# A graph kernel: count blocks turned straight into columns in front of the matrix, and waits ahead of the compares

## The diff under test

`C` becomes the part behind 3,136 new columns of a larger tile `turned_c`, and the turned blocks are written from the tile's first column on, so that no turned block reaches counts that are still to be read. TensorE transposes straight from `C`; the staging copies and their semaphore are gone. VectorE evicts 14 of 25 pieces instead of 10, ScalarE 11 instead of 15. The last block uses its 53 rows alone, in the iterations too. TensorE's loop over blocks is unrolled. In the edge loop the waits for `rel_loaded`, `cst_made[0]` and `cst_made[1]` move from behind to ahead of the second, third and fourth compare. The memory for GpSimd's DMA descriptors is set to 8,192 bytes.

```diff
+AHEAD = -(-PITCH // 16) * 16
-        C = sb("C", [P, CCOLS], BF16)
+        turned_c = sb("turned_c", [P, AHEAD + CCOLS], BF16)
+        C = turned_c[:, AHEAD:]
-        SPLIT = [(0, 5), (5, 10), (10, 18), (18, HI)]
-        TD = 2 * 5
+        SPLIT = [(0, 7), (7, 14), (14, 20), (20, HI)]
+        TD = 2 * 7
         def turned_cols(w, lo, n):
-            return C[:, bass.ds(w * PITCH + lo, n)]
+            return turned_c[:, bass.ds(w * PITCH + lo, n)]
...
-            def onehots_p(i, s, loads):
-                dve.wait_ge(rel_loaded[s], loads)
+            def onehots_p(i, s):
...
             def add_count(i, u, base):
-                dve.wait_ge(cst_made[u], i + 1)
...
                     beside_gather(n[1])
+                    dve.wait_ge(rel_loaded[1 - s], loads)
                     onehots_c(i + 1, 1 - s, 1)
-                    onehots_p(i + 1, 1 - s, loads)
+                    onehots_p(i + 1, 1 - s)
...
                     beside_gather(n[2])
+                if later(i, 1):
+                    dve.wait_ge(cst_made[0], i)
+                if ahead:
                     onehots_c(i + 1, 1 - s, 2)
                 if later(i, 1):
                     add_count(i - 1, 0, base[1])
                 if ahead:
                     beside_gather(n[3])
+                if later(i, 1):
+                    dve.wait_ge(cst_made[1], i)
+                if ahead:
                     onehots_c(i + 1, 1 - s, 3)
...
-            def copy_block(w, s, k):
-                if later(w, 2):
-                    dve.wait_ge(turned, w - 1)
-                if k < P:
-                    V.memset(stage[s][:, k * HI:P * HI], 0.0)
-                V.tensor_copy(stage[s][:, 0:k * HI], C[:, bass.ds(w * (P * HI), k * HI)]).then_inc(staged, 1)
...
-            def turn(w, s):
-                pe.wait_ge(staged, w + 1)
-                if later(w, 2):
+            def turn(w):
+                s = 4 * (w % 2)
+                rows = min(P, NODES - w * P)
+                if w >= 2:
                     pe.wait_ge(turn_a, w - 1)
                     pe.wait_ge(turn_d, w - 1)
-                v = stage[w % 2 if isinstance(w, int) else s].rearrange("p (t a) -> p t a", a=HI)
+                v = C[:, w * P * HI:(w * P + rows) * HI].rearrange("p (t a) -> p t a", a=HI)
...
-                        last = T.matmul(banks[n][:, o:o + 3 * FEAT], C[:, b * PITCH + m * P:b * PITCH + (m + 1) * P],
-                                        y3[tp][:, b, :, :].rearrange("p k f -> p (k f)"),
+                        k = P if b < BLOCKS - 1 else LASTN
+                        last = T.matmul(banks[n][:, o:o + 3 * FEAT], turned_c[0:k, b * PITCH + m * P:b * PITCH + (m + 1) * P],
+                                        y3[tp][0:k, b, :, :].rearrange("p k f -> p (k f)"),
...
-    nc = bacc.Bacc("TRN2", target_bir_lowering=False, num_devices=1)
+    nc = bacc.Bacc("TRN2", target_bir_lowering=False, num_devices=1, dynamic_dma_scratch_size=8192)
```

More of the change, by code:

```diff
@@ L43 @@
 PITCH = -(-NODES // 8) * 8
-assert (BLOCKS - 1) * PITCH + BLOCKS * P <= CCOLS
+AHEAD = -(-PITCH // 16) * 16
+assert all((w + 1) * PITCH <= AHEAD + w * P * HI for w in range(BLOCKS))
 SCANS = CHUNKS
@@ L230, in build @@
         s_x1pad, s_x1, s_res, s_out, s_out2 = sem("s_x1pad"), sem("s_x1"), sem("s_res"), sem("s_out"), sem("s_out2")
-        staged, turned, turn_a, turn_d = sem("staged"), sem("turned"), sem("turn_a"), sem("turn_d")
+        turned, turn_a, turn_d = sem("turned"), sem("turn_a"), sem("turn_d")
+        s_front = sem("s_front")
         m_done, m_read = sem("m_done"), sem("m_read")
@@ L643, in _, with turn_out @@
             act.wait_ge(edges_done, 1)
-            def turn_out(w, s):
+            def turn_out(w, s, k=P):
                 act.wait_ge(turned, w + 1)
@@ L648, in turn_out @@
                     lo, hi = SPLIT[f][0] * P, min(SPLIT[f][1] * P, NODES)
-                    ins = A.activation(turned_cols(w, lo, hi - lo), bankb[4 * s + f][:, 0:hi - lo], ACT.Copy)
+                    ins = A.activation(turned_cols(w, lo, hi - lo)[0:k], bankb[4 * s + f][0:k, 0:hi - lo], ACT.Copy)
                 ins.then_inc(turn_a, 1)
@@ L660, in _ @@
                     turn_out(4 * m + u, u % 2)
-            turn_out(BLOCKS - 1, 0)
+            turn_out(BLOCKS - 1, 0, LASTN)
             act.wait_ge(flag2_set, 1)
@@ L688, in _ @@
             V.memset(x_sb[:, BLOCKS - 1, :], 0.0).then_inc(s_pads, 1)
+            V.memset(turned_c[:, NODES:AHEAD], 0.0).then_inc(s_front, 1)
             V.memset(eps, EPS).then_inc(s_h3one, 1)
@@ L908, in edges @@
             def edges():
-                onehots_p(0, 0, 16)
+                dve.wait_ge(rel_loaded[0], 16)
+                onehots_p(0, 0)
                 for j in range(TILES):
@@ L922, in edges @@
                 for u in range(2):
+                    dve.wait_ge(cst_made[u], BATCHES)
                     add_count(BATCHES - 1, u, base[1 + u])
@@ L986, in _, with turn_out @@
             V.memset(x1[:, BLOCKS - 1, :], 0.0).then_inc(s_x1pad, 1)
-            def copy_block(w, s, k):
-                if later(w, 2):
-                    dve.wait_ge(turned, w - 1)
-                if k < P:
-                    V.memset(stage[s][:, k * HI:P * HI], 0.0)
-                V.tensor_copy(stage[s][:, 0:k * HI], C[:, bass.ds(w * (P * HI), k * HI)]).then_inc(staged, 1)
-            def turn_out(w, s):
-                dve.wait_ge(turned, w + 1)
[L999 to L1006, removed]
+            def turn_out(w, s, k=P):
+                dve.wait_ge(turned, w + 1)
+                V.tensor_copy(turned_cols(w, 0, TD * P)[0:k].rearrange("p (f n) -> p f n", f=2),
+                              psum_b[0:k, 4 * s:4 * s + 2, 0:TD * P // 2]).then_inc(turn_d, 1)
             V.tensor_scalar(deg, DEG, 1.0, None, ALU.max).then_inc(dmx, 1)
-            copy_block(0, 0, P)
-            copy_block(1, 1, P)
             dve.wait_ge(m_done, 1)
@@ L1022, in _ @@
             turn_out(0, 0)
-            copy_block(2, 0, P)
             link(V.tensor_tensor(x1, x1, tmpf, ALU.add))
@@ L1026, in _ @@
             turn_out(1, 1)
-            copy_block(3, 1, P)
             link(V.scalar_tensor_tensor(out=ah, in0=wide(stats[:, 0, :]), scalar=-1.0 / FEAT, in1=x1, op0=ALU.mult, op1=ALU.add))
@@ L1030, in _ @@
             turn_out(2, 0)
-            copy_block(4, 0, P)
             link(V.tensor_reduce(stats[:, 0, :], tmpf, AX.X, ALU.add))
@@ L1034, in _ @@
             turn_out(3, 1)
-            copy_block(5, 1, P)
             dve.wait_ge(sdd, 1)
@@ L1040, in _ @@
             turn_out(4, 0)
-            copy_block(6, 0, P)
             link(V.tensor_scalar(ah, ah, 0.0, None, ALU.max))
@@ L1045, in _ @@
             turn_out(5, 1)
-            copy_block(7, 1, P)
             turn_out(6, 0)
-            copy_block(8, 0, P)
             turn_out(7, 1)
-            with dve.Fori(2, BLOCKS // 4 - 1) as m:
+            with dve.Fori(2, BLOCKS // 4) as m:
                 for u in range(4):
[L1052 to L1057, removed]
+                    turn_out(4 * m + u, u % 2)
+            turn_out(BLOCKS - 1, 0, LASTN)
             dve.wait_ge(turn_d, BLOCKS)
@@ L1060, in _ @@
             dve.wait_ge(y_set, 1)
+            dve.wait_ge(turn_a, BLOCKS)
             V.memset(maxima, 0.0).then_inc(scanned, 1)
@@ L1105, in _ @@
                         dve.wait_ge(scanned, at + 1)
-                        V.tensor_tensor(maxima, maxima, C[:, bass.ds(at * SCAN, SCAN)], ALU.max).then_inc(scanned, 1)
+                        V.tensor_tensor(maxima, maxima, turned_c[:, bass.ds(at * SCAN, SCAN)], ALU.max).then_inc(scanned, 1)
             dve.wait_ge(scanned, (ITERS - 2) * SCANS + 1)
@@ L1335, in _ @@
             pe.wait_ge(edges_done, 1)
-            def turn(w, s):
-                pe.wait_ge(staged, w + 1)
-                if later(w, 2):
+            def turn(w):
+                s = 4 * (w % 2)
+                rows = min(P, NODES - w * P)
+                if w >= 2:
                     pe.wait_ge(turn_a, w - 1)
                     pe.wait_ge(turn_d, w - 1)
-                v = stage[w % 2 if isinstance(w, int) else s].rearrange("p (t a) -> p t a", a=HI)
+                v = C[:, w * P * HI:(w * P + rows) * HI].rearrange("p (t a) -> p t a", a=HI)
                 for f, (lo, hi) in enumerate(SPLIT):
                     for a in range(lo, hi):
-                        last = T.transpose(bankb[4 * s + f][:, (a - lo) * P:(a - lo + 1) * P], v[:, :, a], identb[:, :])
+                        last = T.transpose(bankb[s + f][0:rows, (a - lo) * P:(a - lo + 1) * P], v[:, :, a], identb[:, :])
                 last.then_inc(turned, 1)
@@ L1354, in _ @@
             last.then_inc(m_done, 1)
-            turn(0, 0)
+            turn(0)
             pe.wait_ge(dmx, 1)
             pe.wait_ge(m_read, 1)
[L1358 to L1363, removed]
+            for w in range(1, BLOCKS):
+                turn(w)
+            pe.wait_ge(s_front, 1)
             pe.wait_ge(turn_a, BLOCKS)
```

## The computation

```python
# layer 0: edge MLP, summed by destination
msg = jnp.concatenate([x_i, x_j - x_i], axis=-1)      # 64 features per edge
h = relu(msg @ W1 + b1); h = relu(h @ W2 + b2); h = relu(h @ W3 + b3)
x = x + segment_sum(h @ W4 + b4, dst) / max(cnt, 1)
# layer 1: ten iterations of a normalised propagation over the same edges
h = relu(layernorm(x)); out = h
for _ in range(10):
    out = segment_sum(w[:, None] * out[col], row) * 0.9 + h * 0.1
x = x + out / gamma
```

## Where the time went without the edit

| what | value |
|---|---|
| time, median of 3 runs | 1407.41 us (1406.98 to 1411.55) |
| profiled execution | 1406.6 us, span 1404.7 us |
| mean granted TensorE clock | 0.988 |
| busy PE / DVE / ACT / POOL | 83% / 73% / 40% / 59% |
| chain that ended last, by line | POOL gathers 44%, issue 27%, iterations' matmuls 19%, transposes 2%, staging copies 1% |

### Its profile

The page is one execution under the profiler, slowest core; times in us unless marked ns, Lnnn a source line. Parts: engine busy times, 40 slices in busy tenths (PEclk is TensorE's granted clock), DMA queues, the critical chain, the costliest instruction groups (busy, mean ns, idle before and its releaser), DMA issues.

```text
span 1404.7 us, 44224 instructions
## 1 busy us (share of the span) xinstructions
PE 1167.0 (83%) x13946; PEld 906.8 (65%) x13946; DVE 1023.5 (73%) x2683; ACT 566.2 (40%) x1077; POOL 822.9 (59%) x819
## 2 busy tenths in 40 slices
PE   5898877787778777887788777877787889999998
PEld 3565555555555555555555555555557789999998
DVE  8777777777777777777777777777775856676764
ACT  4654444444444444445444444444443720000000
POOL 8777777777777777777777777777770400000000
PEclk8899999999999999999999999999998999999999
DMA  5522222222222222222222222222221000000000
GB/s 126 112 55 48 50 50 50 48 50 50 49 49 49 50 50 49 49 50 50 49 48 50 50 49 49 50 50 50 48 46 13 0 2 3 3 3 3 3 3 14
DMA packets 132514, 58.68 MB, mean 42 GB/s; under 512 B 99776, under 2 KB 118919, under 8 KB 132306
## 3 DMA queue, kind: packets, MB, share of 16 engines
q1 hardware_dynamic: 106518, 31.43, 10.2%
q0 software_dynamic: 25088, 25.74, 10.0%
q10 hardware_dynamic: 844, 0.54, 0.2%
HBM read 51.92 MB, written 3.86 MB: 40 GB/s over the span
## 4 chain that ended last, share of the span: by engine, by line
POOL 44%; issue 27%; PE 23%; DVE 3%; ACT 1%; DMA 1%; POOLq 0%; SPq 0%; DVEq 0%; ACTq 0%
POOL work L480 44%; PE psum L1372 19%; PE psum L1347 2%; DVE work L995 1%; PE psum L1353 0%; DVE C L999 0%; PE psum L1201 0%; DMA dcol_d<-work 0%; DVE sT L765 0%; PE psum L1244 0%; PE psum L1275 0%; DMA work<-q_tab,idx 0%; POOLq L488 0%; ACT C L649 0%; ACT C L558 0%
## 5 line engine op out<-in xcount | busy, mean ns | idle before, releaser
L480 POOL DMA_INDIRECT work<-q_tab,idx x784 | 781.1, 996 | 240.8 <-issue 238.2
L833 DVE TENSOR_SCALAR work<-iota_c,key 128x500 bf16<-128x500 f16 x784 | 274.9, 351 | 227.9 <-DMA work<-q_tab,idx 215.8
L607 ACT ACTIVATE work<-psum 128x500 bf16<-128x500 f32 x392 | 230.2, 587 | 270.6 <-DVE C L858 245.5
L1213 PE MATMUL psum<-work 128*128 128x128 f32 x784 | 140.1, 301 | 169.3 <-DMA work<-q_tab,idx 169.3
L1372 PE MATMUL psum<-sT,C 128*128 128x96 bf16 x6250 | 265.8, 206 | 1.9 <-ACT C L649 1.9
L1372 PEld LDWEIGHTS psum<-sT,C 128*128 128x128 bf16 x6250 | 265.7, 98 | 2.0 <-ACT C L649 2.0
L1275 PE MATMUL psum<-work 128*128 128x500 bf16 x784 | 239.3, 373 | 0.0
L1213 PEld LDWEIGHTS psum<-work 128*128 128x128 f32 x784 | 102.6, 190 | 206.1 <-DMA work<-q_tab,idx 204.8
L1244 PE MATMUL psum<-w3s,work 128*128 128x64 f32 x1568 | 197.6, 269 | 0.0
L1244 PEld LDWEIGHTS psum<-w3s,work 128*128 128x128 f32 x1568 | 192.6, 193 | 2.6 <-issue 0.3
L858 DVE TENSOR_TENSOR C<-work,C 128x500 bf16 x392 | 165.5, 422 | 10.0 <-ACT work L607 6.9
(11 more groups left out here) (158 smaller groups left out, 994.2 us busy)
## 6 DMA issues: line engine op xcount, KB each, us to landing
work<-rel_d SPq DMA_DIRECT2D x196, 96.0 KB
work<-q_tab,idx POOLq DMA_INDIRECT x784
work<-p_tab SPq DMA_DIRECT2D x392, 12.0 KB
idx<-idx_d SPq DMA_DIRECT2D x196, 2.0 KB, 1.6
sT<-C SPq DMA_DIRECT2D x1, 1000.0 KB, 10.6
C<-C SPq DMA_DIRECT2D x1, 800.0 KB, 13.0
p_tab<-work SPq DMA_DIRECT2D x1, 768.0 KB, 5.5
q_tab<-work SPq DMA_DIRECT2D x1, 512.0 KB, 4.2
```

The source lines that it names most:

```text
L480: G.indirect_dma_start(out=gat[:, q, j % 2, j // 2, :], out_offset=None, in_=q_tab, in_offset=bass.IndirectOffsetOnAxis(ap=idx[:, q, j:j + ...
L607: A.activation(cst[:, u, :], CP[u][:, 0:PCOLS], ACT.Copy).then_inc(cst_made[u], 1)
L833: made = V.tensor_scalar(ohC[:, s, j, :], iota_c[:, :], kcol[:, j:j + 1], None, ALU.is_equal)
L1213: last = T.matmul(bank[:, c * P:(c + 1) * P], gat[:, q, c, :, :].rearrange("p u f -> p (u f)"), ident, start=start and c == 0, stop=not st ...
```

## Expected

The prediction took GpSimd's gathers to bound the edge loop and TensorE's own pace to rule the changed turning stage. 1,407.4 - 38 - 11 gave about 1,358 us; it predicted 1,359 us, range 1,347 to 1,400.

## Measured

The edit cost 3.2% of the run time.

The changed kernel takes 1450.56 us (median of four runs, 1449.78 to 1453.62) against 1407.2 us before (1405.8 to 1411.55): 1.0315 times the time, 95% interval 1.0295 to 1.0334, about 43 us slower. The profiled execution has a span of 1447.9 us.

A forecast was written before the change was run, and what follows sets the result against it.

The forecast's parts named there:

- The iterations, "keep their pace": Iterations on TensorE: the 6,250 matmuls were to keep their pace, so no time was added or taken off.
- The edge loop, 38 us less: Edge loop, bound by GpSimd's gathers: 0.067 us saved on three gathers in four over about 190 batches, 38 us.
- the good place: Edge loop: compare start 0.02 us ahead of its gather, leaving it at 0.94 us; a second wait was to bring it.
- The turning stage, 11 us less: Turning of count blocks: without the copy, TensorE's pace rules, 18 blocks at 1.77 us, end near 1,122 instead of 1,133.
- The rival named for a slower end: Edge loop: second wait delays compares only 0.05 us, gathers held longer, 28 us more, about 1,425 us; slower by over 0.3%: 0.08.

## Review

### Why the prediction was wrong

The forecast was 1,359 us; 1,450.6 us were measured. It had three terms: the edge loop, the turning stage and the iterations. Of the 92 us between the two, 53 lie in the iterations, which were taken to stay the same, and 41 in the edge loop, which was to win 38 and lost 2.6; the stretch between them came out 2 us better than forecast.

**The iterations, "keep their pace": the step that failed most, and the main cause of the result.** The change lets the last block use its 53 rows alone, and the prediction counted matmuls, 6,250 before and after, without asking what a matmul of another shape does to its neighbours. The iterations' matmuls went from 265.8 to 319.3 us, +53.5 us. With the last block padded to 128 rows, and all else of the change kept, they take 265.8 us again and the kernel 1398.8 us. With 96 rows the kernel takes 1400.1 us, with 64 rows 1451.4 us, and with the 53-row matmuls five in a row 1409.9 us. So the price is 0.21 us for each visit from 128 rows to 53 or 64 and back; here there are 250 visits, in a stream of matmuls of 43 ns. The weight loads show it as idle time without a name, 78 ns ahead of the small load and 53 ns ahead of the next large one. The other 84 ns are in their busy time, (286.6 - 265.7) us / 250: a load still takes 92 to 98 ns, but around a visit the loads overlap less, and time in which two overlap counts once. By the Trainium skill, page TensorEngine Tiling (Array Packing), section Tiling Modes, a change of tiling mode drains TensorE, and its modes have 128, 64 or 32 rows. The runs fit this: 96 rows cost nothing, 64 cost all of it. That the mode is what changes is argued from there; no row shows it.

That the shapes change could be read in the diff; the prediction put no price on it.

**The edge loop, 38 us less: wrong as well, by its step that a second wait moves a compare to the good place.** Every step has four gathers on GpSimd and four compares on VectorE. The one compare that started late, 0.02 us ahead of its gather, went with a gather of 0.94 us instead of 1.01. It was also the only one with a second wait, and the prediction took the wait for the reason. The code of the loop holds two steps, odd and even: six of their eight compares got a second wait. Only the odd step's second compare came late by it (0.05 us ahead, gather 0.94 us). The odd step's third came 0.02 us later, with a longer gather (1.03 us), and four did not move. With the waits put back (and 128 rows in every matmul) these two start 0.16 us ahead again. Against the gain, the even step's first compare, late before with a second wait that the change left alone, came early in the changed kernel, and its gather went from 0.95 to 1.02 us. So a second wait decides it neither way. The three effects add up to about 3 us more: the mean gather went from 996 to 1000 ns, and the last gather came 2.6 us later instead of 38 us earlier. Which part of the change moved the even step's first compare, and why the same wait moves one compare and not another, is open.

That a gather's length goes with the compare's start held over the whole trace: in the changed kernel a compare 0.02 to 0.05 us ahead goes with 0.94 us, one 0.14 us ahead with 1.02 to 1.03 us, one 0.15 to 0.16 us ahead with 1.01 us. The long gathers end 0.80 to 0.82 us behind the end of their compare, whether this started 0.16 or 0.10 us ahead, as if the rest of the gather had waited for it. By the Trainium skill, page SBUF — State Buffer, section SBUF: two separate sides, VectorE in a 2-port performance mode and GpSimd share a pair of ports as an exclusive lock. The long gathers fit such a wait, 0.06 to 0.12 us. The short ones do not fit by themselves, as their compares start first too, by 0.02 to 0.05 us; and that the compare runs in such a mode, no run shows. An attempt to move the compares with a memset ahead of them brought no other one to the good place (kernel 1403.1 us, mean gather 1011 ns), so that this is the cause is argued and not shown.

**The turning stage, 11 us less: right, in mechanism and size.** Without the staging copies TensorE's transposes set the pace, 1.78 us for a block where 1.77 was forecast, and the stretch from the first transpose to the first product fell from 60.5 to 49.5 us. How much of it is due to the copies, to ScalarE's smaller share or to the unrolled loop was not tried apart. With 128 rows in all matmuls, 1398.8 against 1407.6 us, most of it reaches the end.

**The rival named for a slower end** (about 1,425 us, from compares that a second wait delays too little, so that they hold their gathers 0.05 us longer) was another mechanism than the one that ruled, and it was right in the sign of the result by luck. A small form of it did occur: the odd step's third compare, 0.02 us later, with a gather 0.02 us longer, 2 us in all. The cost that ruled had no price in the prediction.

### What to carry to other kernels

Cutting a matmul's unused rows saved nothing in this stream (266.9 us for the iterations with 96 rows, 265.8 us with 128), and it cost 0.21 us each time the stream went from 128 rows to 64 or 53 and back. Pad with zeros, stay at 96 rows as tried here, or put the small matmuls together. Price a change of shape inside a stream of matmuls by its neighbours, not by its own size. And when one of four like instructions behaves well, a difference in the code beside it is a guess, until the trace of a kernel that has it in all four says so.

### What the runs showed of the hardware

Going from matmuls of 128 rows to 53 or 64 rows and back cost 0.21 us a visit, five times the 43 ns that a matmul of this stream takes, while 96 rows cost none that the weight loads show (0.0 us of idle time ahead of 250 loads). Five matmuls of 53 rows in a row shared one such price: 276.2 us for the iterations, against 319.3 us with the same matmuls spread out.

A compare on VectorE that started 0.10 us ahead of a gather's issue went with the longest of the steady gathers, 1.06 us, one that started 0.16 us ahead with 1.01 us, and one that started 0.05 us ahead or less with the shortest, 0.94 us. The dependence has a step, and a compare that starts a little later can go with a longer gather before it goes with a shorter one.
